# GpSimd's order of indirect DMAs: the edge scatters cut into seven pieces, three of them between groups of value gathers

**Trace summary.** One profiled execution on the slowest core, in us unless ns is written; L12 is line 12 of the kernel. 1 busy time (PEld: TensorE's weight loads), 2 busy tenths in 40 slices (PEclk: granted clock), 3 DMA queues, 4 the chain that ended last, 5 costly groups with the idle time before them and its releaser, 6 DMA issues.

```text
span 2255.4 us, 27635 instructions
## 1 busy us (share of the span) xinstructions
PE 1703.3 (76%) x7580; PEld 1165.5 (52%) x7580; DVE 994.3 (44%) x2243; ACT 451.4 (20%) x994; POOL 1299.7 (58%) x1287
## 2 busy tenths in 40 slices
PE   1635798999999005997058988888855599999996
PEld 1435565777877002443023333333325488888885
DVE  8966798211111827452046666666665411111110
ACT  1444552222221001221000000000002132333331
POOL 0257783777777757777757777777730133333332
PEclk9856998999999557999566566665555699999998
DMA  7310000122221063742043333333352476666664
GB/s 179 115 37 7 3 4 15 39 67 43 62 55 40 13 192 104 245 157 69 2 146 105 105 105 105 105 105 105 105 114 65 141 196 194 193 195 191 192 192 131
DMA packets 196711, 239.01 MB, mean 106 GB/s; under 512 B 61181, under 2 KB 157122, under 8 KB 196194
## 3 DMA queue, kind: packets, MB, share of 16 engines
q1 hardware_dynamic: 127730, 146.29, 20.3%
q0 software_dynamic: 55792, 78.77, 15.5%
q10 hardware_dynamic: 13120, 13.11, 1.7%
HBM read 168.74 MB, written 68.19 MB: 105 GB/s over the span
## 4 chain that ended last, share of the span: by engine, by line
POOL 34%; PE 30%; issue 14%; DVE 12%; DMA 7%; ACT 1%; DVEq 0%; SPq 0%; POOLq 0%; ACTq 0%
POOL arena L635 11%; POOL rec_c L601 11%; POOL pay L617 11%; PE psum L1175 10%; PE psum L1187 10%; DMA arena<-tab_rel,arena 5%; PE psum L1141 2%; PE psum L960 2%; DVE arena L1542 1%; POOL arena L623 1%; PE psum L1068 1%; PE psum L1006 1%; DVE got L1296 1%; PE psum L1165 1%; DVE arena L1260 1%
## 5 line engine op out<-in xcount | busy, mean ns | idle before, releaser
L1141 PE MATMUL psum<-arena,hot 128*128 128x256 f32 x832 | 437.6, 637 | 173.4 <-DMA arena<-tab_rel,arena 157.4
L601 POOL DMA_INDIRECT rec_c<-arena x392 | 415.2, 1059 | 119.5 <-issue 119.5
L635 POOL DMA_INDIRECT arena<-tab_rel,arena x416 | 393.3, 946 | 142.3 <-issue 96.3
L1141 PEld LDWEIGHTS psum<-arena,hot 128*128 128x128 f32 x832 | 191.0, 284 | 420.1 <-issue 150.1
L617 POOL DMA_INDIRECT pay<-tab_src,src_sorted x256 | 243.3, 950 | 108.4 <-issue 77.7
L657 POOL DMA_INDIRECT acc_out<-arena,slot_ids x64 | 101.9, 1592 | 282.3 <-DVE arena L1902 185.1
L1588 DVE TENSOR_SCALAR hot<-psum,arena 128x128 f32<-128x128 f32 x416 | 170.1, 410 | 185.8 <-PE psum L1141 177.9
L1175 PE MATMUL psum<-arena 128*128 128x256 f32 x1024 | 228.0, 382 | 0.8 <-ACT arena L886 0.8
L1187 PE MATMUL psum<-arena 128*128 128x256 f32 x1024 | 226.3, 380 | 0.0
L1175 PEld LDWEIGHTS psum<-arena 128*128 128x128 f32 x1024 | 196.1, 192 | 27.6 <-ACT arena L886 1.2
L1187 PEld LDWEIGHTS psum<-arena 128*128 128x128 f32 x1024 | 192.5, 190 | 24.5
(11 more groups left out here) (372 smaller groups left out, 1825.2 us busy)
## 6 DMA issues: line engine op xcount, KB each, us to landing
arena<-in_L_ffn_W SPq DMA_DIRECT2D x64, 1024.0 KB, 5.4
tab_rel<-arena SPq DMA_DIRECT2D x104, 256.0 KB, 2.3
tab_y<-arena ACTq DMA_DIRECT2D x20, 640.0 KB, 3.4
arena<-tab_y SPq DMA_DIRECT2D x20, 640.0 KB, 8.8
arena<-tab_rel,arena POOLq DMA_INDIRECT x416, 2.8
rec_c<-arena POOLq DMA_INDIRECT x392, 2.1
arena<-in_L_ffn_W SPq DMA_DIRECT2D x8, 512.0 KB, 5.5
pay<-tab_src,src_sorted POOLq DMA_INDIRECT x256, 2.4
```

What stands on the lines that cost most here:

```text
L601: pool.indirect_dma_start(rec_c, bass.IndirectOffsetOnAxis(ap=pk[:, c, 3:4].bitcast(I32), axis=0), pk[:, c, :], None).then_inc(slot, 16)
L635: pool.indirect_dma_start(rel_rows[:, j % 16, :], None, tab_rel, bass.IndirectOffsetOnAxis(ap=index_rel[:, j:j + 1], axis=0)).then_inc(slo ...
L1141: pe.matmul(ps[q % 4][:, 0:D], hot[:, q % 4, :], rel_rows[:, w * 8 + q, :], start=True, stop=True).then_inc(s("rel_spread"), 1)
```

**Timings so far.**

| What | Number |
|---|---|
| Time, median of 3 | 2258.27 us |
| Profiled execution: time / span | 2257.17 / 2255.4 us |
| Granted TensorE clock, mean | 0.799 |
| Busy: PE / DVE / ACT / GpSimd | 1703.3 / 994.3 / 451.4 / 1299.7 us |
| Scatters of edge records, L601 | 392, mean 1059 ns, 0.30 us between two |
| Source gathers, L617 | 256, mean 950 ns |
| Relation gathers, L635 | 416, mean 946 ns |
| Share of the chain that ended last | GpSimd 34%, PE 30%, issue 14%, DVE 12% |

**Computes.**

```python
edge_index = jnp.stack([src, dst])
x = x + _L0_gnn_ref(_layernorm(x), edge_index, ...)        # 1: attention over 4 heads, one pair of ends for each node
x = x + _L0_ffn_ref(_layernorm(x)[None], ...)[0]           # 2: a second graph (32768 edges) picks 2 of 4 experts
x = x + _L1_gnn_ref(_layernorm(x), edge_weight, W, src, dst, edge_type_8)   # 3
x = x + _L1_ffn_ref(_layernorm(x)[None], ...)[0]           # 4: top 2 of 8 experts

# 1
tmp = einsum('nh,nhd->nd', alpha[:n], xt[col[:n]])         # "value gathers": rows of xt at col
# 2
alpha = ee / (denom[dst] + 1e-16); msg = h[src] * alpha    # "source gathers": rows of h at src
agg = segment_sum(msg, dst); ...; out = sum_e g_e * (gelu(x @ W1[e] + b1[e]) @ W2[e] + b2[e])
# 3
transformed = einsum('ni,rio->rno', h, weight)             # 8 relations
msg = transformed[edge_type, edge_src] * norm[:, None]     # "relation gathers"
agg = segment_sum(msg, edge_dst); relu(agg)
```

**Change tried.** The scatters stand in seven pieces instead of four. Of the 392, 12, 6 and 6 (a1 to a3) stand in front of the third, fourth and fifth group of value gathers. Then c1 has 60, c2 64, c3 66, and c4 the other 178. The waits for `places` and `pad_out` move up, to the front of a1. The value gathers become five stages with slots counted from `FIRST`, as before 0 to 4 or 5 to 9. The number of indirect DMAs and their contents are unchanged.

```diff
+        SCATTERS = {"a1": 12, "a2": 6, "a3": 6, "c1": 60, "c2": 64, "c3": 66, "c4": CC - 214}
-        for key, n in (("c1", 64), ("c2", 48), ("c3", 56), ("c4", CC - 168)):
+        for key, n in SCATTERS.items():
             C_AT[key], C_NEXT = C_NEXT, C_NEXT + n
-        STAGES = [("val", BIG_TILES * 2, 16, NB), ("c1", 16, 16, 64), ("start", 16, 16, NB), ("c2", 16, 16, 48), ("src", 16, 16, CB),
-                  ("c3", 16, 16, 56), ("sum", 16, 16, NB), ("c4", 16, 16, CC - 168), ("rel", 16, 16, TC)]
+        STAGES = [("val0", BIG_TILES * 2, 0), ("val1", BIG_TILES * 2, BIG_TILES), ("a1", 16, 0), ("val2", BIG_TILES * 2, 0), ("a2", 16, 0),
+                  ("val3", BIG_TILES * 2, BIG_TILES), ("a3", 16, 0), ("val4", BIG_TILES * 2, 0), ("c1", 16, 0), ("start", 16, 0), ("c2", 16, 0),
+                  ("src", 16, 0), ("c3", 16, 0), ("sum", 16, 0), ("c4", 16, 0), ("rel", 16, 0)]
...
         def slot_free(key, j):
-            return START[key][j % SLOTS[key]] + STEP[key] * (j // SLOTS[key])
+            k = FIRST[key] + j
+            return START[key][k % SLOTS[key]] + 16 * ((k // SLOTS[key]) - (1 if k % SLOTS[key] < FIRST[key] else 0))
...
-            for t in range(NB):
-                g, w, q = t // BIG_TILES, t // BIG_TILES % 2, t % BIG_TILES
+            def values(g):
                 if g >= 2:
                     pool.wait_ge(s("val_used"), g - 1)
-                slot = slot_turn("val", t)
-                pool.indirect_dma_start(got[:, w * BIG_TILES + q, 0:D + HEADS], None, tab_val,
-                                        bass.IndirectOffsetOnAxis(ap=ends[:, t, 0:1], axis=0)).then_inc(slot, 16)
+                for q in range(BIG_TILES):
+                    slot = slot_turn(f"val{g}", q)
+                    pool.indirect_dma_start(got[:, g % 2 * BIG_TILES + q, 0:D + HEADS], None, tab_val,
+                                            bass.IndirectOffsetOnAxis(ap=ends[:, g * BIG_TILES + q, 0:1], axis=0)).then_inc(slot, 16)
...
+            values(0)
+            values(1)
             pool.wait_ge(s("places"), 1)
             pool.wait_ge(s("pad_out"), 16)
+            for g in range(2, GROUPS):
+                scatter(f"a{g - 1}")
+                values(g)
             scatter("c1")
...
             def mix(g):
                 w = g % 2
                 for q in range(BIG_TILES):
-                    dve.wait_ge(s(f"got{w * BIG_TILES + q}"), landed("val", g, w, True, q))
+                    dve.wait_ge(s(f"got{w * BIG_TILES + q}"), START[f"val{g}"][w * BIG_TILES + q] + 16)
```

More of the change, by code:

```diff
@@ L366, in graph_layers @@
                                                 "std_agg", "top_exp0", *(f"std_rel{g}" for g in range(GROUPS)), "std_gate", "top_exp1"))}
+        SCATTERS = {"a1": 12, "a2": 6, "a3": 6, "c1": 60, "c2": 64, "c3": 66, "c4": CC - 214}
         C_AT, C_NEXT = {}, 0
-        for key, n in (("c1", 64), ("c2", 48), ("c3", 56), ("c4", CC - 168)):
+        for key, n in SCATTERS.items():
             C_AT[key], C_NEXT = C_NEXT, C_NEXT + n
         assert C_NEXT == CC
-        STAGES = [("val", BIG_TILES * 2, 16, NB), ("c1", 16, 16, 64), ("start", 16, 16, NB), ("c2", 16, 16, 48), ("src", 16, 16, CB),
-                  ("c3", 16, 16, 56), ("sum", 16, 16, NB), ("c4", 16, 16, CC - 168), ("rel", 16, 16, TC)]
-        SLOTS = {name: slots for name, slots, step, n in STAGES}
-        STEP = {name: step for name, slots, step, n in STAGES}
-        COUNT = {name: n for name, slots, step, n in STAGES}
+        STAGES = [("val0", BIG_TILES * 2, 0), ("val1", BIG_TILES * 2, BIG_TILES), ("a1", 16, 0), ("val2", BIG_TILES * 2, 0), ("a2", 16, 0),
+                  ("val3", BIG_TILES * 2, BIG_TILES), ("a3", 16, 0), ("val4", BIG_TILES * 2, 0), ("c1", 16, 0), ("start", 16, 0), ("c2", 16, 0),
+                  ("src", 16, 0), ("c3", 16, 0), ("sum", 16, 0), ("c4", 16, 0), ("rel", 16, 0)]
+        COUNT = {**SCATTERS, **{f"val{g}": BIG_TILES for g in range(GROUPS)}, "start": NB, "src": CB, "sum": NB, "rel": TC}
+        SLOTS = {name: slots for name, slots, first in STAGES}
+        FIRST = {name: first for name, slots, first in STAGES}
         START, END = {}, {}
         at = [0] * 16
-        for name, slots, step, n in STAGES:
+        for name, slots, first in STAGES:
             START[name] = list(at)
-            for j in range(n):
-                at[j % slots] += step
+            for j in range(COUNT[name]):
+                at[(first + j) % slots] += 16
             END[name] = list(at)
@@ L392, in landed @@
             per = SLOTS[key] // 2
-            base, step = START[key][w * per + q] + STEP[key], STEP[key]
+            base, step = START[key][w * per + q] + 16, 16
             return base + step * (g // 2) if early else (g - w) * (step // 2) + base
         def slot_free(key, j):
-            return START[key][j % SLOTS[key]] + STEP[key] * (j // SLOTS[key])
+            k = FIRST[key] + j
+            return START[key][k % SLOTS[key]] + 16 * ((k // SLOTS[key]) - (1 if k % SLOTS[key] < FIRST[key] else 0))
         assert CC <= 512
@@ L579, in slot_turn @@
             def slot_turn(key, j):
-                slot = s(f"got{j % SLOTS[key]}")
+                slot = s(f"got{(FIRST[key] + j) % SLOTS[key]}")
                 if slot_free(key, j) > 0:
```

**Effect.** New time over old: 0.9745, so faster.

The changed kernel took 2200.24 us, the median of 4 runs (2199.81 to 2201.64), against 2257.98 us before (4 runs). The ratio is 0.9745, with a 95% interval of 0.9728 to 0.9762. That is 57.7 us less; 2200 us had been predicted.

A forecast was written before the change was run, and what follows sets the result against it. The prediction took GpSimd's issuing of scatters to bound the kernel just before the relation gathers. Taking 46 scatters out of c4 at 1.26 us each gives 58 us: 2258.3 - 58 = 2200 us, range 2193 to 2211.

The forecast's parts named there:

- the predicted price of 1.26 us for a scatter at the end of c4: End of c4: scatters follow one another every 1.26 us, so 46 taken out shorten the path by 58 us.
- that floor: Before the relation gathers: scatters taken out of c4 count only while c4 ends behind TensorE's transform, at 1060.3 us.
- the room that was left: End of c4: it would land at about 1070 us, still some 10 us behind TensorE.
- the sum: Whole kernel: the whole 58 us from c4 should count, 2258.3 - 58 = 2200 us.
- 8 predicted: a1 to a3: 33 us against 24.7 us of waits; 8 us over, less 5 us for 4 scatters leaving c1.
- The chain that the prediction feared: Value gathers to segment sums: late gathers delay three mixing steps, pushing on through first experts; about 2265 us, slower 0.02.

**Why the prediction was right.**

The main cause is one: the 46 scatters that left the last piece, c4, shortened the wait for the sorted edge records one for one. c4's last scatter landed at 1071.10 us instead of 1127.94, 56.8 us earlier: c4 itself was 57.5 us shorter (1.25 us for each scatter) and began 0.7 us late. The first relation gather was issued 56.85 us earlier (1085.88 instead of 1142.73 us). The rest of the kernel took what it had taken (1112.2 against 1112.7 us). The measured time fell by 57.7 us.

**What bounds the stage.** The prediction read that GpSimd's issuing of scatters bounds the kernel in front of the relation gathers, since TensorE had ended its transform at 1060.3 us and VectorE sat idle for 79.70 us until the sorted records came. After the change that idle time was 22.60 us, and TensorE ended at the same place. With 26 scatters taken out of c4 and the order among the value gathers left as it was, the kernel took 2225.26 us: 33.0 us for 26, or 1.27 us each, beside 57.7 us for 46, or 1.25 us each. So the predicted price of 1.26 us for a scatter at the end of c4 holds at two amounts. In one row the prediction misread the trace: the scatter issued at 1124.60 us was the last but one, and the last was issued at 1125.86 us, 2.08 us before its landing. Neither the landing at 1127.9 us nor the pace of 1.26 us changes by that.

**How far it holds.** The prediction said that a scatter counts only while c4 ends behind TensorE. With c4 cut by 78 more scatters (their records left out of the sum), the time fell by 20.9 us in one run and not by 78 x 1.26 = 98 us, and GpSimd waited 94.2 us for the transformed rows. The change stopped short of that floor. The prediction put the room that was left at some 10 us, from c4's landing to TensorE's end; that run shows 21.7 us at the first relation gather, because behind the last landing the load of the sorted records and the stores queued after it take another 14.8 us, while with c4 cut short the relation gathers began 3.5 us after TensorE's end (1064.23 - 1060.71): 10.4 + 14.8 - 3.5 = 21.7 us. That slip did not touch the sum.

**Whether the 46 fit into earlier waits.** The prediction put the 46 into GpSimd's earlier waits at 1.36 us a scatter. With 16 more, the piece ahead of the source gathers (c2) ran for 97.9 us instead of 73.1 (274.10 to 372.02 us, 273.65 to 346.77 before): 25 us of the wait there (22 predicted, 30.7 there; 6.1 left). The 10 more in the piece ahead of the segment sums (c3) took 12.7 us of theirs (14 predicted, 23.1 there; 10.4 left). The 24 between the value gathers took 32.0 us (33 predicted), but put the start of the next piece (c1) off by 11.6 us, from 145.34 to 156.90 us (8 predicted): one group's first gather waited 1.9 us for the slot of a scatter, and single gathers took up to 1.86 us instead of 0.95. That used up the 5.3 us ahead of the segment starts and 1.3 us more; the source gathers then began 0.7 us late. So two of these costs were predicted some 3 us too low. The sum came out because the two large waits had 6.1 and 10.4 us to spare.

**Whether the mixing suffers.** The prediction let the value gathers start some 7 us late each and expected VectorE's mixing to lose nothing or a few us, since they are issued a group ahead of their use. The three late groups began 8.5, 12.8 and 11.2 us late, and the lead of a group did not cover all of it. That the mixing lost almost nothing has another reason, which the prediction did not name. VectorE did wait for the late value gathers, 1.53 and 1.48 us, but the next step of the mix waits for ScalarE's exponential, and this wait shrank by nearly as much. VectorE's timeline before (start us, us; in brackets idle time and releaser):

```profile
132.75 0.17 DVE L1491 TENSOR_REDUCE share_of<-share 128x5 f32<-128x20 f32 x1 [5.59 <-ACT share L756]
```

and after:

```profile
127.92 0.18 DVE L1493 TENSOR_TENSOR share<-left,got 128x20 f32<-128x20 f32 x1 [1.53 <-DMA got<-tab_val,ends]
...
133.00 0.18 DVE L1499 TENSOR_REDUCE share_of<-share 128x5 f32<-128x20 f32 x1 [4.26 <-ACT share L764]
```

The product behind it began 0.25 us late (133.65 instead of 133.40 us). The chain that the prediction feared, delays pushing on from the value gathers to the segment sums, came to 0.7 us there (806.19 instead of 805.50 us).

**What each part is worth.** The new order among the value gathers alone, with c4 left at 224, is worth nothing: 2258.47 us, ratio 1.0001 (0.9991 to 1.0010), since GpSimd only waited 24 us longer for the segment starts. Moving all 46 out of c4 but putting the 24 in one piece behind the value gathers took 2210.62 us. So the moving brings 47.6 us and the order the last 10.4 us, by giving the 24 a place where GpSimd would wait anyway. This run came out 7.6 us above the 2203 us expected of it: c4 was to begin 2 to 3 us late and began 8.7 us late. In front of it c3 ran 4.6 us past the moment at which the sum gathers begin in the changed kernel, and the first sum gather then waited another 4.07 us for a slot that a scatter of c3 held, which landed 5.51 us after its issue. Of the 10.4 us, 7.8 stand in the trace at the first relation gather; the rest is not accounted for.

**What to carry to other kernels.**

Work that an in-order queue owes to a late stage is free in any earlier wait of the same queue, up to the length of that wait; price the gain by what the work takes at its old place, and the cost by what it takes at the new one. Filling an early wait is worth nothing by itself: it pays only when the queue's last piece gets shorter, and only until another engine's end sets the time instead. A consumer that starts late may cost nothing if its next step waits for another engine anyway.

**What the runs showed of the hardware.**

A scatter's issue on GpSimd took 0.96 us alone, but up to 8.30 us beside certain operations of VectorE. The changed kernel's timelines of GpSimd and of VectorE (start us, us):

```profile
759.50 8.30 POOL L604 DMA_INDIRECT rec_c<-arena  x1 [0.30 <-issue]
768.11 0.96 POOL L604 DMA_INDIRECT rec_c<-arena  x1 [0.30 <-issue]
```

```profile
758.27 8.69 DVE L1651 TENSOR_TENSOR arena<-arena,pay 128x4096 f32<-128x4096 f32 x1 [0.68 <-ACT arena L847]
```

The issue began 1.23 us after VectorE's product of two SBUF tensors and ended 0.84 us behind it. Two others in c3 took 2.60 and 2.56 us beside subtractions of two SBUF tensors of 2.69 and 2.72 us, and they too ended 0.84 and 0.83 us behind them. Over 274 to 376 us, where VectorE is busy, the 64 scatters of c2 took 1.23 us in the mean, and the 178 of c4 1.00 us. So a scatter costs 1.53 us with its pause of 0.30 us in c2 and 1.30 us in c4.

The Trainium skill says in GPSIMD Engine Reference, Specifications, that GpSimd's SBUF interfaces are shared with VectorE, and that instructions of VectorE with two SBUF inputs contend with it; the 8.30 us beside the 8.69 us product agrees with this.

From issue to landing a small scatter took 2.08 us at the end of c4, with 2 GB/s moved over 1067 to 1071.1 us, and 2.2 us in the median of the 153 of c4 from 860 to 1060 us, with 162 GB/s moved. It took 5.51 us in the run with all 46 moved and nothing between the value gathers, where it fell on the large loads behind the store of the segment sums: 351 GB/s were moved over 808.5 to 814 us, and the median of the nine scatters from 800 to 816 us was 5.5 us. That the loads slowed them is inferred from the coincidence; no run took them away. The Trainium skill (DMA: Bandwidth & Descriptors, Anatomy of one DMA) gives about 2.0 us as the fixed cost of a DMA issued by GpSimd; the 2.08 us agrees, the 5.51 us is above it.
